# Gram products of a recommendation tower: one 32-column strip of the PE array per sample in place of one full-width product per four samples

## The chip, the cores and the metric

The program runs on one core of a Trainium2 chip. The time is the device time of one execution in microseconds (us). TensorE (PE) multiplies matrices: a weight load (PEld) puts the stationary operand into the 128x128 array, and a product streams the moving operand past it into PSUM. VectorE (DVE) and ScalarE (ACT) copy out of PSUM, GpSimd (POOL) issues the gathers, and SyncE (SP) the plain loads.

## The reference

Each of 512 samples looks up 26 embedding rows of 128 numbers and has one dense row. The 27 rows give a 27x27 matrix of dot products, the gram; its 351 entries above the diagonal and the dense row go through three layers. All is float32.

```
e = jnp.stack([tbl_0[ids[:, 0]], ..., tbl_25[ids[:, 25]]], axis=1)            # 512 x 26 x 128
combined = jnp.concatenate([e, r_dense_x[:, None, :]], axis=1)                # 512 x 27 x 128
interact = jnp.einsum('bfd,bgd->bfg', combined, combined)                     # 512 x 27 x 27
z = interact[:, _TRIU_I, _TRIU_J]                                             # 512 x 351
h = jnp.concatenate([z, r_dense_x], axis=1)
h = jnp.maximum(h @ W_top1 + b_top1, 0.0)
h = jnp.maximum(h @ W_top2 + b_top2, 0.0)
y = h @ W_top3
```

## The kernel before

The 512 samples are four tiles of 128, numbered t = 0 to 3. Everything is unrolled and synchronised by semaphores written out by hand; each engine works through one list of instructions in program order, and that list is the order of the work.

Six of the 26 tables (1000 rows each) are not gathered. DVE makes one-hot matrices of the ids (L526) and PE multiplies them with the table (`look_up`, L286 and L295), for tiles 0 and 1 at the start, and for tiles 2 and 3 in pieces between the other work of tiles 0 and 1. The other 20 rows of each sample come by 80 gathers on POOL (L259), one after the other in the order of tiles. PE transposes them in groups of four slots (`turn_group`, L323), and DVE and ACT move the groups into `xt` (`move_group`), which holds for each sample a block of 32 columns: 27 slots and 5 zero pads. There are two copies of `xt`, for even and odd tiles.

`grams(t)` (L326 to L349) then makes the products. One product takes four samples: its stationary operand is 123 neighbouring columns of `xt` (three blocks of 32 and 27 of the fourth), its moving operand the 4 x 27 = 108 slot columns of the same four. Of the 123x108 result only the four 27x27 blocks on the diagonal are wanted; they lie at partitions 0, 32, 64 and 96, each at another column range. A float32 product is two passes in the trace, each with a weight load and a product, so the 32 products of a tile are 64 of each. They come in four quarters q of eight products. A quarter fills two PSUM banks of `bank_g[q % 2]`, so quarters 2 and 3 must wait until quarters 0 and 1 have been moved out.

`move_gram` (L471) moves one 27-partition block of a quarter to `gram`, so a quarter is four copies of 27 partitions x 216 numbers. In tiles 0 to 2 ACT makes all four for q = 0, 1 and 2; in quarter 3 (which is moved in two halves, `move_last_grams`, L479) and in the whole of tile 3 DVE makes two of the four (`dve_takes_part`, L487). `fold` (L351) transposes `gram` in seven pieces once all four quarters are moved; `move_pairs`, `turn_pairs` (L367), layer 1 (L378, L391), layer 2 (L404) and layer 3 (L413) follow.

What PE does between `grams(t)` and `fold(t)` differs: in tiles 0 and 1 it is a look-up (L295, 16 passes), in tile 2 one group of transposes for tile 3, in tile 3 nothing.

```
for t in range(TILES):
    grams(t)
    if t < 2:
        look_up(1, 2 * t)
    if t == 2:
        turn_group(3, 0)
    fold(t)
```

Of the kernel before, what the change touches and what calls it, by code (L numbers as in the profile page):

```python
# [38 lines left out]
TILES = BATCH // P  # L39
FEATURES = 26  # L40
DIM = 128
SLOTS = FEATURES + 1
# [39 lines left out]
def dlrm_tower(nc, dense, ids, onehot_ids, tables, w1_pairs, w1_dense, b1, w2, b2, w3, out):  # L82
    with ExitStack() as ctx:
# [68 lines left out]
        gram_half_ready = sem("gram_half_ready")  # L152
# [111 lines left out]
        def _(pe):  # L264
            def look_up(u, k):
# [9 lines left out]
                if k == batch_tables(b)[0] and u == 1 and b > 0:  # L275

                    pe.wait_ge(xt_dve, groups_moved(1)[0])
                    pe.wait_ge(xt_act, groups_moved(1)[1])
                if u == 0 and k < WHOLE:
# [20 lines left out]
            def turn_group(t, g):  # L300
# [12 lines left out]
                if t == 0 and g == 5:  # L313

                    pe.wait_ge(embedded, BATCHES)
                for n, s in enumerate(group_slots(g)):
# [9 lines left out]
            def grams(t):  # L326
# [7 lines left out]
                for q in range(QUADS):  # L334
                    if q >= 2:

                        if t + 1 == TILES:
                            pe.wait_ge(gram_dve, t + q - 1)
                        pe.wait_ge(gram_act, QUADS * t + q - 1)
                    for n in range(RQ):  # L340
                        p0 = S * (q * RQ + n)
                        at = SLOTS * S * (n % GROUP)

                        mm = pe.matmul(bank_g[q % 2][0:FP * (S - 1) + SLOTS, n // GROUP, at:at + SLOTS * S],  # L344
                                       xt[t % 2].rearrange("d p f -> d (p f)")[:, FP * p0:FP * (p0 + S - 1) + SLOTS],
                                       xt[t % 2][:, p0:p0 + S, 0:SLOTS], start=True, stop=True)
                        if q == QUADS - 1 and n == GROUP - 1:
                            mm.then_inc(gram_half_ready, 1)
                    mm.then_inc(gram_ready, 1)  # L349

            def fold(t):  # L351

                pe.wait_ge(gram_dve, t + QUADS if t == TILES - 1 else t + 1)
                pe.wait_ge(gram_act, QUADS * t + QUADS)
# [63 lines left out]
            pe.wait_ge(pads_ready, 4)  # L418
# [52 lines left out]
        def move_gram(eng_copy, q, s, banks=range(2)):  # L471

            rows = slice(FP * s, FP * s + SLOTS)
            src = bank_g[q % 2][rows, banks[0]:banks[-1] + 1, 0:GROUP * S * SLOTS].rearrange("f b (r s g) -> f b r s g", r=GROUP, s=S)
            r0 = q * RQ + GROUP * banks[0]
            dst = gram[rows, :, r0:r0 + GROUP * len(banks)].rearrange("f g (b r) -> f b r g", b=len(banks))
            return eng_copy(dst, src[:, :, :, s, :])

        def move_last_grams(eng, eng_copy, t, quadrants):  # L479

            for bank, ready, count in ((0, gram_half_ready, t + 1), (1, gram_ready, QUADS * t + QUADS)):
                eng.wait_ge(ready, count)
                for s in quadrants:
                    last = move_gram(eng_copy, QUADS - 1, s, range(bank, bank + 1))
            return last

        def dve_takes_part(t, q):  # L487


            return q == QUADS - 1 or t == TILES - 1  # L490
# [23 lines left out]
        def _(dve):  # L514
# [33 lines left out]
            dve.memset(gram[:, :, :], 0.0).then_inc(pads_ready, 1)  # L548
# [10 lines left out]
            for t in range(TILES):  # L559
# [10 lines left out]
                for q in range(QUADS - 1):  # L570
                    if dve_takes_part(t, q):
                        dve.wait_ge(gram_ready, QUADS * t + q + 1)
                        move_gram(copy, q, 0)
                        move_gram(copy, q, 1).then_inc(gram_dve, 1)
                move_last_grams(dve, copy, t, range(2)).then_inc(gram_dve, 1)
# [125 lines left out]
```

## Time and profile before

| | |
|---|---|
| three timed runs | 143.67, 143.93, 144.00 us; median 143.93 us |
| the profiled execution: span from first to last instruction | 142.3 us |
| PE products, PE weight loads | 110.7 us (78%), 102.1 us (72%), 816 of each |
| DVE, ACT, POOL | 63.1 us (44%), 52.3 us (37%), 88.8 us (62%) |
| gram products L344 | 256 passes, 30.0 us |
| gram copies, ACT L606 and DVE L516 | 58 copies, 27.6 us; 22 copies, 8.5 us |
| gathers L259 | 80, 88.1 us |

The span starts at the first instruction; the timed runs hold some 1.6 us more, which lie outside it. A pass on PE overlaps the next weight load and the end of the pass before, so busy times of PE and PEld are not to be added, and the distance from one start to the next is what counts. Mean times of a helper's line (L606, L516, L323) mix shapes, so they are read by form below.

### The profile page before, as it was taken

The numbers are of one execution on the slowest core, as the hardware profiler recorded it, in microseconds if no ns is written. First come the engines' busy times: TensorE is split into PE (matmuls) and PEld (weight loads), VectorE is DVE, ScalarE is ACT, GpSimd is POOL, SyncE is SP. The second block draws the span as 40 slices with busy tenths as digits, with TensorE's granted clock in tenths as the row PEclk, the third lists the DMA queues.
The fourth block names the chain that finished last, engine by engine and source line by source line (L and its number), as shares of the span: only waits on it lengthen the run. The fifth ranks groups of instructions, "written<-read, shape, count | busy, mean of one in ns | idle before, by whom it ended". The sixth has DMA issues, their size and how long they took to land.

```text
span 142.3 us, 2109 instructions
## 1 busy us (share of the span) xinstructions
PE 110.7 (78%) x816; PEld 102.1 (72%) x816; DVE 63.1 (44%) x153; ACT 52.3 (37%) x132; POOL 88.8 (62%) x86
## 2 busy tenths in 40 slices
PE   0006928984657988699999799999988599997794
PEld 0005707864557977599989699999887599896692
DVE  6192270032948990951349843012403422367211
ACT  0000000015506339923153984013399522366311
POOL 1577787778887887877779977777777770000000
PEclk9999995999555699999999999999999999999999
DMA  6444444446995443112120011211111120000000
GB/s 63 133 165 143 158 160 159 159 164 192 231 242 145 137 158 110 54 45 58 55 55 23 0 40 52 60 55 55 55 48 44 55 60 18 0 5 0 0 0 1
DMA packets 6378, 11.95 MB, mean 84 GB/s; under 512 B 1965, under 2 KB 3977, under 8 KB 6264
## 3 DMA queue, kind: packets, MB, share of 16 engines
q1 hardware_dynamic: 3410, 6.06, 13.7%
q0 software_dynamic: 2560, 5.25, 13.0%
q10 hardware_dynamic: 399, 0.52, 2.2%
q8 instruction: 6, 0.10, 0.3%
q14 instruction: 3, 0.02, 0.1%
HBM read 11.82 MB, written 0.00 MB: 83 GB/s over the span
## 4 chain that ended last, share of the span: by engine, by line
PE 42%; DMA 25%; ACT 12%; SPq 10%; DVE 5%; issue 4%
DMA raw<-in_table 13%; DMA id_rows<-in_onehot_ids 11%; PE bank_m L391 10%; ACT gram L606 10%; PE bank_t L295 8%; PE bank_g L344 8%; SPq L229 7%; PE bank_g L404 5%; PE bank_g L357 2%; DVE onehot L526 2%; PE bank_t L323 2%; PE bank_m L378 2%; PE bank_g L367 2%; DVE xt L516 1%; ACT pairs L606 1%
## 5 line engine op out<-in xcount | busy, mean ns | idle before, releaser
L259 POOL DMA_INDIRECT x<-in_table,ids_sb x80 | 88.1, 1102 | 27.5 <-issue 24.1
L344 PE MATMUL bank_g<-xt 128*123 128x108 f32 x256 | 30.0, 275 | 3.3 <-ACT gram L606 2.2
L344 PEld LDWEIGHTS bank_g<-xt 128*123 128x123 f32 x256 | 28.3, 187 | 5.4 <-ACT gram L606 3.2
L606 ACT COPY gram<-bank_g 27x216 f32<-27x216 f32 (+1 forms) x58 | 27.6, 475 | 10.7 <-PE bank_g L344 9.9
L295 PE MATMUL bank_t<-onehot,table_hi 125*128 125x256 f32 x72 | 21.8, 331 | 7.6 <-DVE onehot L526 4.2
L286 PE MATMUL bank_t<-onehot,raw 125*128 125x256 f32 x48 | 15.6, 497 | 15.0 <-DVE onehot L526 11.8
L526 DVE TENSOR_SCALAR onehot<-id_rows,row_id 125x512 fp32r<-125x512 int32 (+1 forms) x56 | 21.3, 451 | 11.8 <-DMA id_rows<-in_onehot_ids 8.1
L286 PEld LDWEIGHTS bank_t<-onehot,raw 125*128 125x128 f32 x48 | 12.2, 260 | 17.8 <-issue 15.4
L295 PEld LDWEIGHTS bank_t<-onehot,table_hi 125*128 125x128 f32 x72 | 16.3, 226 | 8.7 <-DVE onehot L526 4.7
L295 PE MATMUL bank_t<-onehot,table_lo 125*128 125x256 f32 x72 | 21.0, 318 | 0.0
L295 PEld LDWEIGHTS bank_t<-onehot,table_lo 125*128 125x128 f32 x72 | 16.5, 229 | 0.0
L391 PE MATMUL bank_m<-zt,w1p_sb 105*128 105x128 f32 x128 | 15.1, 276 | 0.1
L391 PEld LDWEIGHTS bank_m<-zt,w1p_sb 105*128 105x128 f32 x128 | 14.6, 192 | 0.3 <-DVE zt L585 0.3
L516 DVE COPY gram<-bank_g 27x108 f32<-27x108 f32 (+1 forms) x22 | 8.5, 387 | 11.9 <-PE bank_g L344 11.7
L621 ACT ACT_TABLE_LOAD x1 | 1.3, 1283 | 31.6 <-DVE upper L537 31.6
L537 DVE TENSOR_SCALAR upper<-raw 125x1024 uint32<-125x1024 uint32 x6 | 4.3, 712 | 15.9 <-DMA raw<-in_table 15.9
L655 ACT ACTIVATE h<-bank_m,b_sb 128x128 f32<-128x128 f32 x8 | 2.5, 363 | 16.5 <-PE bank_m L391 16.5
L404 PE MATMUL bank_g<-h,w_sb 128*128 128x128 f32 x64 | 7.9, 277 | 0.0
L590 DVE TENSOR_SCALAR h<-bank_m,b_sb 128x128 f32<-128x128 f32 x8 | 2.4, 347 | 11.7 <-PE bank_m L391 11.7
L404 PEld LDWEIGHTS bank_g<-h,w_sb 128*128 128x128 f32 x64 | 7.5, 192 | 0.0
L542 DVE TENSOR_TENSOR table_lo<-raw,upper 125x1024 fp32r<-125x1024 f32 x6 | 7.3, 1221 | 0.1
L516 DVE COPY xt<-bank_t 128x512 f32<-128x512 f32 x5 | 3.5, 693 | 7.7 <-PE bank_t L323 7.7
(47 smaller groups left out, 87.6 us busy)
## 6 DMA issues: line engine op xcount, KB each, us to landing
raw<-in_table SPq DMA_DIRECT2D x6, 500.0 KB
x<-in_table,ids_sb POOLq DMA_INDIRECT x80, 2.8
w1p_sb<-in_w_pairs SPq DMA_DIRECT2D x1, 840.0 KB, 7.2
id_rows<-in_onehot_ids SPq DMA_DIRECT2D x1, 750.0 KB
w_sb<-in_w SPq DMA_DIRECT2D x1, 512.0 KB, 9.9
id_rows<-in_onehot_ids SPq DMA_DIRECT2D x1, 500.0 KB
dense_sb<-in_dense ACTq DMA_DIRECT2D x1, 256.0 KB, 7.7
w1d_sb<-in_w_dense SPq DMA_DIRECT2D x1, 256.0 KB, 9.7
```

Source lines behind the costliest of these rows:

```text
L229: sp.dma_start(raw[k][:, :], tables[f].rearrange("(p c) d -> p (c d)", c=RC)).then_inc(table_loaded[k], 16)
L259: pool.indirect_dma_start(x[t % 2][:, s - K, :], None, tables[f][:, :], bass.IndirectOffsetOnAxis(ap=ids_sb[:, t, f:f + 1], axis=0)).then_ ...
L286: mm = pe.matmul(out, raw[k][:, c * DIM:(c + 1) * DIM], onehot[n % 2].bitcast(F32)[:, k % 2, c, :], start=(c == 0), stop=(c == RC - 1))
L295: mm = pe.matmul(out, table[k][:, c * DIM:(c + 1) * DIM], onehot[n % 2][:, k % 2, c, :], start=(c == 0 and part == 0), stop=(c == RC - 1 a ...
L344: mm = pe.matmul(bank_g[q % 2][0:FP * (S - 1) + SLOTS, n // GROUP, at:at + SLOTS * S], xt[t % 2].rearrange("d p f -> d (p f)")[:, FP * p0: ...
L391: mm = pe.matmul(bank_m[n // 2][:, (n % 2) * P:(n % 2 + 1) * P], w1p_sb[:, j, n * P:(n + 1) * P], zt[:, :, j, :], start=False, stop=(j == ...
L404: mm = pe.matmul(bank_g[0][:, m, 0:P], w2_sb[:, n, m * P:(m + 1) * P], h1[:, n, :], start=(n == 0), stop=(n == C1 - 1))
L516: return dve.tensor_copy(o, i)
L526: dve.tensor_scalar(onehot[n % 2][:, i:i + len(ks), c, :], id_rows[:, ks[0]:ks[0] + len(ks), u * PAIR * P:(u + 1) * PAIR * P], row_id[0:RP ...
L537: dve.tensor_scalar(upper[n % 2].bitcast(U32)[:, :], raw[k].bitcast(U32)[:, :], HIGH_BITS, None, ALU.bitwise_and).then_inc(upper_ready, 1)
L542: dve.tensor_tensor(table_lo[k][:, :], raw[k][:, :], upper[n % 2][:, :], ALU.subtract).then_inc(lo_ready, 1)
L606: return act.copy(o, i)
```

## The change

The gram of each sample is a product of its own. The stationary operand is the sample's block of 32 columns (pads included), the moving operand its 27 slots. The four samples of one group p = 4r + a go to output partitions 32a to 32a + 31, that is into four column strips of the array, and to the same columns of PSUM. A tile has 128 such products (256 passes) in place of 32 (64 passes). A quarter of 32 samples now fills 216 columns of one bank on all 128 partitions, so each of the four quarters has a bank of its own, PE no longer waits inside `grams(t)`, and a quarter is moved by one copy of 128 partitions x 216 numbers: q = 0 and 2 by ACT, q = 1 and 3 by DVE, in every tile. The source is read with a stride of 27, and `gram` is written in runs of eight. The zeroing of `gram` at the start goes, and two waits on `dense_moved` are added before instructions of PE that reuse a bank.

```
-                for q in range(QUADS):
-                    if q >= 2:
-                        if t + 1 == TILES:
-                            pe.wait_ge(gram_dve, t + q - 1)
-                        pe.wait_ge(gram_act, QUADS * t + q - 1)
-                    for n in range(RQ):
-                        p0 = S * (q * RQ + n)
-                        at = SLOTS * S * (n % GROUP)
-                        mm = pe.matmul(bank_g[q % 2][0:FP * (S - 1) + SLOTS, n // GROUP, at:at + SLOTS * S],
-                                       xt[t % 2].rearrange("d p f -> d (p f)")[:, FP * p0:FP * (p0 + S - 1) + SLOTS],
-                                       xt[t % 2][:, p0:p0 + S, 0:SLOTS], start=True, stop=True)
-                        if q == QUADS - 1 and n == GROUP - 1:
-                            mm.then_inc(gram_half_ready, 1)
+                    for r in range(RQ):
+                        for a in range(S):
+                            p = S * (q * RQ + r) + a
+                            mm = pe.matmul(bank_g[q // 2][FP * a:FP * a + FP, q % 2, SLOTS * r:SLOTS * (r + 1)],
+                                           xt[t % 2][:, p, :], xt[t % 2][:, p, 0:SLOTS], start=True, stop=True)
                     mm.then_inc(gram_ready, 1)
...
-                pe.wait_ge(gram_dve, t + QUADS if t == TILES - 1 else t + 1)
-                pe.wait_ge(gram_act, QUADS * t + QUADS)
+                pe.wait_ge(gram_dve, QUADS // 2 * (t + 1))
+                pe.wait_ge(gram_act, QUADS // 2 * (t + 1))
...
+        def move_gram(eng, eng_copy, done, t, q):
+
+            eng.wait_ge(gram_ready, QUADS * t + q + 1)
+            src = bank_g[q // 2][:, q % 2, 0:SLOTS * RQ].rearrange("p (r g) -> p g r", g=SLOTS)
+            eng_copy(gram[:, :, RQ * q:RQ * (q + 1)], src).then_inc(done, 1)
...
-            dve.memset(gram[:, :, :], 0.0).then_inc(pads_ready, 1)
...
+                for q in range(1, QUADS, 2):
+                    move_gram(dve, copy, gram_dve, t, q)
...
+                for q in range(0, QUADS, 2):
+                    move_gram(act, copy, gram_act, t, q)
```

On PE, from the products of tile 2 (t = 2, `xt0`) to its `fold` (L357 before, L350 after; L323 and L325 are the group of tile 3). Before:

```order
L344 MATMUL bank_g0<-xt0 123x108 [waits embedded,xt_act,xt_dve]
L344 MATMUL bank_g0<-xt0 123x108 x7
L344 MATMUL bank_g1<-xt0 123x108 x8
L344 MATMUL bank_g0<-xt0 123x108 [waits gram_act]
L344 MATMUL bank_g0<-xt0 123x108 x7
L344 MATMUL bank_g1<-xt0 123x108 [waits gram_act]
L344 MATMUL bank_g1<-xt0 123x108 x7
L323 MATMUL bank_t0<-ident,x1 128x128 [waits landed1_6]
L323 MATMUL bank_t0<-ident,x1 128x128 [waits landed1_7]
L323 MATMUL bank_t0<-ident,x1 128x128 [waits landed1_8]
L323 MATMUL bank_t0<-ident,x1 128x128 [waits landed1_9]
L357 MATMUL bank_g0<-ident,gram 128x128 [waits gram_act,gram_dve]
```

The same stretch of PE after:

```order
L340 MATMUL bank_g0<-xt0 32x27 [waits embedded,xt_act,xt_dve]
L340 MATMUL bank_g0<-xt0 32x27 x63
L340 MATMUL bank_g1<-xt0 32x27 x64
L325 MATMUL bank_t0<-ident,x1 128x128 [waits landed1_6,dense_moved]
L325 MATMUL bank_t0<-ident,x1 128x128 [waits landed1_7]
L325 MATMUL bank_t0<-ident,x1 128x128 [waits landed1_8]
L325 MATMUL bank_t0<-ident,x1 128x128 [waits landed1_9]
L350 MATMUL bank_g0<-ident,gram 128x128 [waits gram_act,gram_dve]
```

The 32 products with two waits among them have become 128 with none; the order around them stands, and `dense_moved` is added to the first transpose.

On ACT, the moves of tile 2 from the last ones of `xt` to the first of `pairs`. Before:

```order
L606 COPY dense_t<-bank_t 128x128
L606 COPY gram<-bank_g 27x8x27 [waits gram_ready]
L606 COPY gram<-bank_g 27x8x27 x3
L606 COPY gram<-bank_g 27x8x27 [waits gram_ready]
L606 COPY gram<-bank_g 27x8x27 x3
L606 COPY gram<-bank_g 27x8x27 [waits gram_ready]
L606 COPY gram<-bank_g 27x8x27 x3
L606 COPY gram<-bank_g 27x4x27 [waits gram_half_ready]
L606 COPY gram<-bank_g 27x4x27
L606 COPY gram<-bank_g 27x4x27 [waits gram_ready]
L606 COPY gram<-bank_g 27x4x27
L606 COPY pairs<-bank_g 128x4x16 [waits fold_ready]
```

The same stretch of ACT after:

```order
L579 COPY xt<-bank_t 128x128x4 [waits group_ready]
L579 COPY xt<-bank_g 128x128x4 [waits group_ready]
L579 COPY xt<-bank_t 128x128 [waits group_ready]
L579 COPY dense_t<-bank_t 128x128
L579 COPY gram<-bank_g 128x27x8 [waits gram_ready] x2
L579 COPY pairs<-bank_g 128x4x16 [waits fold_ready]
```

Sixteen copies of 27 partitions on ACT (and four on DVE) have become two on ACT and two on DVE, of 128 partitions each.

## Rows read from the trace of the kernel before

**Rows 1.** The page: span, and the granted clock of TensorE in 40 slices.
```profile
span 142.3 us, 2109 instructions
...
PEclk9999995999555699999999999999999999999999
```

**Rows 2.** Chain that ended last, in time: start us, us, what.
```profile
60.34 2.18 PE bank_t L295 x16
...
81.28 1.97 PE bank_g L344 x16
...
101.37 1.98 PE bank_g L344 x16
...
103.37 0.52 ACT gram L606
...
111.17 0.14 issue
111.31 0.97 PE bank_g L357 x7
...
122.39 5.42 PE bank_g L344 x48
...
130.44 0.97 PE bank_g L357 x7
```

**Rows 3.** Timeline: start us, us, engine, operation, count, idle before and its releaser.
```profile
50.80 3.69 PE L344 MATMUL bank_g<-xt 128*123 128x108 f32 x32 [0.69 <-DVE xt L516]
...
74.11 0.30 PEld L413 LDWEIGHTS bank_m<-h,w_sb 128*1 128x1 f32 x4 [0.16 <-issue]
...
74.11 0.60 PE L413 MATMUL bank_m<-h,w_sb 128*1 128x128 f32 x4
...
74.85 3.51 PEld L344 LDWEIGHTS bank_g<-xt 128*123 128x123 f32 x32 [0.45 <-DVE xt L516]
...
74.96 6.39 DVE L526 TENSOR_SCALAR onehot<-id_rows,row_id 125x512 fp32r<-125x512 int32 x16
...
83.00 0.19 PEld L295 LDWEIGHTS bank_t<-onehot,table_hi 125*128 125x128 f32 x1
...
100.91 0.34 ACT L606 COPY dense_t<-bank_t 128x128 f32<-128x128 f32 x1
...
120.45 0.91 PEld L323 LDWEIGHTS bank_t<-ident,x 128*128 128x128 f32 x8
...
133.79 3.65 PEld L391 LDWEIGHTS bank_m<-zt,w1p_sb 105*128 105x128 f32 x32 [0.27 <-DVE zt L585]
```

**Rows 4.** Groups by form, PE and PEld: busy us, mean ns, idle us before.
```profile
L344 PE MATMUL bank_g<-xt 128*123 128x108 f32 x256 | 30.0, 275 | 3.3 <-ACT gram L606 2.2 <-DVE xt L516 0.7
...
L344 PEld LDWEIGHTS bank_g<-xt 128*123 128x123 f32 x256 | 28.3, 187 | 5.4 <-ACT gram L606 3.2 <-DVE xt L516 2.2
...
L413 PEld LDWEIGHTS bank_m<-h,w_sb 128*1 128x1 f32 x16 | 0.9, 82 | 1.2 <-issue 0.5 <-ACT h L660 0.4 <-DVE h L596 0.2
```

**Rows 5.** Groups by form, ACT.
```profile
L606 ACT COPY gram<-bank_g 27x216 f32<-27x216 f32 x42 | 22.1, 527 | 10.4 <-PE bank_g L344 9.9
```

**Rows 6.** Groups by form, DVE.
```profile
L526 DVE TENSOR_SCALAR onehot<-id_rows,row_id 125x256 fp32r<-125x256 int32 x16 | 5.0, 389 | 2.9 <-DMA id_rows<-in_onehot_ids 2.9
...
L516 DVE COPY xt<-bank_t 128x512 f32<-128x512 f32 x5 | 3.5, 693 | 7.7 <-PE bank_t L323 7.7
...
L516 DVE COPY gram<-bank_g 27x216 f32<-27x216 f32 x6 | 3.1, 521 | 3.1 <-PE bank_g L344 3.1
...
L585 DVE COPY zt<-bank_g 105x256 f32<-105x256 f32 x4 | 1.7, 424 | 4.8 <-PE bank_g L367 4.8
...
L548 DVE MEMSET gram<- 128x864 f32 x1 | 0.8, 778 | 0.1
```

**Rows 7.** Line L259, the gathers: durations, first and last start, time to landing.
```profile
L259 POOL DMA_INDIRECT x<-in_table,ids_sb x80: 940/944/7037, 4.9 to 116.2; - x80
...
DMA to landing us min/median/max: 2.4/2.8/8.6
```

More of the change, by code:

```diff
@@ L151, in dlrm_tower @@
         gram_ready = sem("gram_ready")
-        gram_half_ready = sem("gram_half_ready")
         gram_dve, gram_act = sem("gram_dve"), sem("gram_act")
@@ L278, in look_up @@
                     pe.wait_ge(xt_act, groups_moved(1)[1])
+                    pe.wait_ge(dense_moved, 2)
                 if u == 0 and k < WHOLE:
@@ L315, in turn_group @@
                     pe.wait_ge(embedded, BATCHES)
+                if (t, g) == (3, 0):
+                    pe.wait_ge(dense_moved, 3)
                 for n, s in enumerate(group_slots(g)):
@@ L417, in _ @@
             pe.wait_ge(const_ready, 2)
-            pe.wait_ge(pads_ready, 4)
+            pe.wait_ge(pads_ready, 3)
             for k in range(K):
@@ L469, in move_group @@
                          group_bank(t, g)[:, (n - 1) * P:n * P].rearrange("d (r s) -> d s r", s=S)).then_inc(dense_moved, 1)
[L471 to L490, printed above, removed]
+        def move_gram(eng, eng_copy, done, t, q):
+            eng.wait_ge(gram_ready, QUADS * t + q + 1)
+            src = bank_g[q // 2][:, q % 2, 0:SLOTS * RQ].rearrange("p (r g) -> p g r", g=SLOTS)
+            eng_copy(gram[:, :, RQ * q:RQ * (q + 1)], src).then_inc(done, 1)
         def move_pairs(eng_copy, b):
@@ L569, in _ @@
                         make_onehots(1, batch_tables(b))
[L570 to L575, printed above, removed]
+                for q in range(1, QUADS, 2):
+                    move_gram(dve, copy, gram_dve, t, q)
                 if t == 1:
@@ L624, in _ @@
             act.dma_start(dense_sb[:, :, :], dense_tiles).then_inc(dense_loaded, 16)
-            act.wait_ge(pads_ready, 4)
+            act.wait_ge(pads_ready, 3)
             copy_upper(0)
@@ L638, in _ @@
             for t in range(TILES):
-                for q in range(QUADS - 1):
-                    act.wait_ge(gram_ready, QUADS * t + q + 1)
-                    for s in (range(2, S) if dve_takes_part(t, q) else range(S)):
-                        last = move_gram(copy, q, s)
-                    last.then_inc(gram_act, 1)
-                move_last_grams(act, copy, t, range(2, S)).then_inc(gram_act, 1)
+                for q in range(0, QUADS, 2):
+                    move_gram(act, copy, gram_act, t, q)
                 act.wait_ge(fold_ready, 2 * t + 2)
```

## Prediction

> **What bounds the kernel now.** I read the page's head first: a span of 142.3 us, and a clock row that stands at its top level in every slice from the fifteenth on, at 50 us [rows 1], so all grams run at 2.4 GHz. The median of the timed runs is 143.93 us; the 1.6 us more lie outside the span, and I carry every change of the span over to the median.
>
> Then the chain of waits, in time [rows 2]. Up to 60 us it belongs to loads, and ends on one-hot matrices: the look-up behind the grams of tile 0 starts at 60.34. From there it is PE nearly throughout, with one gap: in tile 2 it passes from the products (from 101.37) to ACT's copies of gram (from 103.37) and returns to PE only at 111.31, for fold. Tile 1 has such copies too, but fold stands behind a look-up there and PE is not idle. So there are four stretches to price, each from the first gram product to the first work of PE that needs it done:
>
> - tile 0: 50.80 to the look-up at 60.34, 9.54 us, set by the one-hots and not by the products [rows 2, 3];
> - tile 1: 74.85 to the look-up's weight load at 83.00, 8.15 us [rows 3]; the chain stands on its last 16 passes from 81.28 [rows 2];
> - tile 2: 101.37 to fold at 111.31, 9.94 us; tile 3: 122.39 to fold at 130.44, 8.05 us [rows 2].
>
> The third view is the timeline of PE and its weight loads. In tile 1, 32 weight loads of 123 columns take 3.51 us [rows 3] and one lasts 187 ns [rows 4], so a pass follows a pass after (3510 - 187) / 31 = 107.2 ns. 64 such passes are 6.9 us a tile; the rest of the three stretches is waiting for copies.
>
> **The change part by part.**
>
> *Products.* 64 passes a tile go, 256 come, of 32 columns in the stationary operand and 27 in the moving one. No row shows such a pass, so I bound p, the time from one to the next. Products: L413 streams 128 columns four times in 0.60 us behind weights of one column [rows 3]; with some 0.275 us for the last [rows 4], a step is 108 ns, 0.85 ns a column, so 27 columns are 23 ns. Weights: a load of 1 column lasts 82 ns, one of 123 lasts 187 ns [rows 4], so a column is 0.86 ns; 91 columns fewer than 123 take 78 ns off the 107.2, which leaves 29 ns. That the load and not the product sets the pace of L344 is seen in L391: 128 columns give (3650 - 192) / 31 = 111.5 ns (192 by the same slope), 4.3 ns more for 5 columns [rows 3]. So if weight loads go on passing one after the other under the products, p is 29 ns. I take 30, a nanosecond for changing the strip. The ends are 23 ns (loads of different strips side by side, only the products in a row) and 29 + 23 = 52 ns (no load beside a product).
>
> The Trainium skill ("TensorE: Matmul & The Clock Gate", section LDWEIGHTS) has a load last its columns divided by 1.2, in ns. That is 0.83 ns a column, a little under the 0.86 of the rows; an estimate by that page takes 75.8 ns off and leaves 31.4 ns, by which the sum below would be 0.4 us in place of 1.5. The measured slope decides here.
>
> *Copies.* The sixteen to twenty copies of a tile become four. Only the last one, DVE's, lies between the last product and fold; the others run beside the products (a quarter then takes 64 x 30 ns = 1.9 us of PE, a copy less than a third of it). 216 numbers written with a wide stride take DVE 521 ns and ACT 527 [rows 5, 6]; the new copy writes runs of eight, as the copies of xt write runs of four. DVE takes 693 ns for 512 and 424 for 256 numbers [rows 6], 1.05 ns each, so 216 are 0.38 us. The ends are 0.38 and 0.52 us; the nearer rows are those that write in runs. If it is 0.52, tiles 2 and 3 lose 0.14 us each.
>
> *Waits and switches.* Inside grams PE waits no longer. The added waits for dense_moved cost nothing: that copy ends at 100.91 + 0.34 = 101.25 for tile 2, ahead of its products [rows 2, 3], and comes as early in tile 1; behind the waiting instruction stands only the work that follows the grams on PE. Where PE goes to narrow weights (L413, one column) it idles 0.16 us [rows 3]; I allow as much when it comes back from strips. In tile 2 the transposes behind the products take that, beside the last copy.
>
> *Zeroing.* DVE's 0.78 us at the start go, but DVE then waits 2.9 us for the id rows [rows 6], so this is worth nothing; without that cover it would be 0.78 us at most.
>
> *The sum.* From the first product's start to the last's is 255p. A last product of 27 columns ends 0.275 - 81 x 0.00085 = 0.20 us later [rows 4]; copy 0.38, handing over 0.14 and 0.03 [rows 2] make fold start at 255p + 0.75; the look-up of tile 1 at 255p + 0.20. With p = 0.030 the first is 8.40, the second 7.85 us.
>
> - tile 0: the products end at about 58.7, and DVE's two copies come behind the one-hots, under the look-up: 0 (the cover, up to 60.34, is gone at p = 36.6 ns);
> - tile 1: 8.15 - 7.85 = 0.30 us won (DVE's one-hots end at 81.35 [rows 3], so its copies are done before fold);
> - tile 2: 9.94 - 8.40 = 1.54 us won; tile 3: 8.40 - 8.05 = 0.35 us lost.
>
> Together 1.49 us, or as a formula 24.44 - 0.765p (p in ns): span 140.8, median 142.4 us. It is a difference of large terms: break-even is at p = 31.9, and 1 ns is 0.77 us. What is late next is the gather: the last starts at 116.2 and lands 2.4 to 2.8 us later, 118.6 to 119.0 [rows 7]. Its transpose is the last of eight that begin at 120.45, at about 121.2 [rows 3], 1.2 us ahead of the grams of tile 3. These can therefore not begin before 119.8 to 120.2, and tiles 1 and 2 together can give at most 2.2 to 2.6 us; 1.84 fits.
>
> **The rivals.**
>
> *Strips side by side: faster still.* Weight loads of different strips overlap, and p falls to the products' 23 ns. Tile 1 would give 2.1 and tile 2 3.3 us; the gathers cut this to 2.2 to 2.6. Tile 3 gives 8.05 - 6.62 = 1.4. Together 3.6 to 4.0 us: 139.9 to 140.3. For it: four strips have separate columns. Against it: both passes of a sample go to the same strip, one behind the other, and in every row of the trace PE spaces loads of one kind evenly.
>
> The Trainium skill ("TensorEngine Tiling (Array Packing)", Key Properties) says that different tiles can execute weight loads and matmuls in parallel; by that rule this rival holds. The same page (Instruction Overhead) gives each matmul about 60 cycles whatever its size, at 2.4 GHz an estimate of 25 ns, which would stop the fall at 25. No row of this trace shows either.
>
> *Short passes don't overlap: slower.* The place is the queue of L340: a load of 32 columns is too short, or bound to the product before it, to be hidden, and each pass takes load and product in turn, 52 ns. 24.44 - 0.765 x 52 = -15.3 us, and tile 0 no longer fits under its cover: 255 x 0.052 + 0.20 - 9.54 = 3.9 us more. 143.9 + 19.3 = 163 us. It decides from p = 32 on; at 40 ns it is 6.2 + 0.9, so 151 us. For it: four times the instructions, where the shortest step the trace shows is 107 ns; a fixed cost of a few ns per pass, invisible there, is enough. Against it: the loads of one column at L413 are wholly hidden under their products [rows 3]. A clock that falls to 1.2 GHz in the grams would double p and end here as well; it stood at 2.4 under L344 [rows 1].
>
> *The narrow products pay for the full array.* Then p stays at 107 ns, and the sum is -57.4 - 17.9: about 219 us. L413's load of 82 against 187 ns speaks against it.
>
> **How the numbers follow.** The forecast, p from 29 to 33 ns, 0.42 (its own range 141.7 to 144.7 us; 0.33 of it faster, 0.06 same, 0.03 slower). Strips side by side 0.17. Passes that don't overlap, wholly or in part, 0.38 (with 0.02 of it near the break-even), full array 0.03. A measurement tells about 0.2%, 0.3 us, from no change. So faster 0.50, same 0.08, slower 0.42. The range reaches down to the strips' price, 139.8, and up to p = 45 ns: 24.44 - 34.4 = -10 and 2.1 for tile 0, 156 us; what lies above is some 0.15.
>
> **What would show it.** Products L340: 1024 passes, and the weight loads of a tile spaced 30 ns (7.9 us from first to last). Spacing of 23 shows the first rival, 40 or more the second; even spacing of load, product, load without overlap would be its mark. Copies of gram: sixteen, DVE near 0.38 us. Fold of tile 2 and of tile 3 about 8.4 us after their first products, ACT gone from the chain there, and the look-up of tile 0 still at 60.3. If the gathers cut in, PE waits for DMA x in the transposes of tile 3. I am wrong if p is off by more than 2 ns, whichever the rest.

## The result and the profile after

The kernel after takes 139.09 us (median of four runs, 138.77 to 140.40), the kernel before 143.80 us beside it (143.35 to 144.00): a ratio of 0.9699, 95% interval 0.9649 to 0.9749. A second measurement gave 139.14 us (six runs) and 0.9701 (0.966 to 0.9741). So it is 4.7 us faster, where 1.5 us were forecast. (Medians are over all runs; ratios are taken between runs of one state, fast or slow, so the two need not agree to the last digit.) The profiled execution took 138.77 us, with a span of 137.0 us against 142.3 before [rows 1].

The head of the page after: the span, and TensorE's granted clock in 40 slices.

```profile
span 137.0 us, 3580 instructions
...
PEclk9999995599995995555999995999999999995599
```

Before, the clock stood at the top from 50 us on [rows 1]; now it falls again at 51, 82 and 123 us. The first of these falls lies in the grams of tile 0, 0.9 us behind their start (a row by stretches: busy us and count of PE, PEld, DVE, ACT, POOL, then the granted clock, DMA share and GB/s):

```profile
51.00:54.00 3.00, 2.69 (x171) 2.40 (x158) 1.65 (x2) 0.68 (x2) 2.39 (x3) 0.51 0.47 152
```

The groups by form (busy us, mean ns of one, idle us before), which answer to [rows 4 to 6]:

```profile
L340 PE MATMUL bank_g<-xt 128*32 128x27 f32 x1024 | 13.9, 202 | 9.6 <-issue 6.5 <-DVE xt L494 2.2
L340 PEld LDWEIGHTS bank_g<-xt 128*32 128x32 f32 x1024 | 11.9, 116 | 12.1 <-issue 7.7 <-DVE xt L494 3.7
...
L494 DVE COPY gram<-bank_g 128x216 f32<-128x216 f32 x8 | 2.9, 378 | 8.5 <-PE bank_g L340 8.5
L579 ACT COPY gram<-bank_g 128x216 f32<-128x216 f32 x8 | 2.7, 339 | 11.7 <-PE bank_g L340 11.7
```

1024 passes are busy for 13.9 us where 256 were for 30.0, and the idle time ahead of them has a new first name, "issue" with 6.5 us: PE stood still with nothing that the profile shows to wait for. The timeline of PE (start us, us, line, operation, count, idle before) shows where:

```profile
76.12 3.02 PE L340 MATMUL bank_g<-xt 128*32 128x27 f32 x228
80.84 0.44 PE L340 MATMUL bank_g<-xt 128*32 128x27 f32 x28 [1.70 <-issue]
...
101.14 2.94 PE L340 MATMUL bank_g<-xt 128*32 128x27 f32 x193
105.07 0.98 PE L340 MATMUL bank_g<-xt 128*32 128x27 f32 x63 [1.00 <-issue]
...
117.95 2.14 PE L340 MATMUL bank_g<-xt 128*32 128x27 f32 x224
121.96 0.45 PE L340 MATMUL bank_g<-xt 128*32 128x27 f32 x32 [1.87 <-issue]
```

The last pass of a row lasts 0.20 us, so in tile 3 a pass follows a pass after (2140 - 200) / 223 = 8.7 ns; in tiles 1 and 2 it is 12.4 and 14.3 ns. Once in each of these tiles PE then stops for 1.0 to 1.9 us; in tile 0 it does so for 1.74. With the stop, the first start lies 4.96, 4.71 and 4.26 us ahead of the last, on average 18.2 ns a pass.

The chain that ended last, in time (start us, us, what), answers to [rows 2]:

```profile
59.05 3.78 PE bank_t L295 x16
...
81.28 3.35 PE bank_t L295 x16
...
85.73 1.92 PE bank_t L295 x16
...
106.84 1.00 PE bank_g L350 x7
...
110.37 3.69 PE bank_m L384 x32
...
122.92 1.77 PE bank_g L350 x7
...
127.90 4.44 PE bank_m L384 x32
```

From these starts and those of before [rows 2, 3] the gain can be laid out without a remainder:

| stretch | before, us | after, us | won, us |
|---|---|---|---|
| start to the look-up of tile 0 | 60.34 | 59.05 | 1.29 |
| from there to the grams of tile 1 | 14.51 | 17.07 | -2.56 |
| grams of tile 1 to the look-up behind them | 8.15 | 5.16 | 2.99 |
| from there to the grams of tile 2 | 18.37 | 19.86 | -1.49 |
| grams to fold, tile 2 | 9.94 | 5.70 | 4.24 |
| fold of tile 2 to the grams of tile 3 | 11.08 | 11.11 | -0.03 |
| grams to fold, tile 3 | 8.05 | 4.97 | 3.08 |
| fold of tile 3 to the end | 11.86 | 14.08 | -2.22 |

The three gram stretches gave 10.3 us, and 6.3 us were lost behind the grams of tiles 0, 1 and 3. These are the places where the clock is low: the look-up takes 3.78 and 3.35 us where the same 16 passes take 1.92 at 85.73; fold of tile 3 takes 1.77 against 1.00 in tile 2, layer 1 (L384) 4.44 against 3.69.

### The profile page after: what moved, and what is told of

Same layout as the page of the kernel before. It is cut to its first block, busy times and chain, and to the rows that moved or that the text cites. A ratio compares the mean times of both kernels' runs of the same rounds, so it can differ in the third digit from the quotient of the medians.

```text
span 137.0 us, 3580 instructions
## 1 busy us (share of the span) xinstructions
PE 100.0 (73%) x1584; PEld 90.8 (66%) x1584; DVE 56.7 (41%) x138; ACT 27.5 (20%) x82; POOL 85.7 (63%) x86
## 3 DMA queue, kind: packets, MB, share of 16 engines
q0 software_dynamic: 2560, 5.25, 14.3%
q1 hardware_dynamic: 3410, 6.06, 14.1%
## 4 chain that ended last, share of the span: by engine, by line
PE 47%; DMA 25%; SPq 11%; issue 7%; DVE 6%; ACT 2%
DMA raw<-in_table 14%; DMA id_rows<-in_onehot_ids 11%; PE bank_m L384 11%; PE bank_t L295 11%; PE bank_g L340 7%; SPq L228 7%; PE bank_g L397 5%; PE bank_g L350 4%; PE bank_m L371 2%; DVE onehot L504 2%; PE bank_t L325 2%; PE bank_g L360 2%; DVE xt L494 2%; ACT pairs L579 1%; PE bank_g L325 1%
## 5 line engine op out<-in xcount | busy, mean ns | idle before, releaser
L258 POOL DMA_INDIRECT x<-in_table,ids_sb x80 | 85.1, 1064 | 27.6 <-issue 23.5
L286 PE MATMUL bank_t<-onehot,raw 125*128 125x256 f32 x48 | 16.7, 523 | 14.7 <-DVE onehot L504 11.5
L286 PEld LDWEIGHTS bank_t<-onehot,raw 125*128 125x128 f32 x48 | 12.9, 275 | 17.8 <-issue 15.1
L340 PE MATMUL bank_g<-xt 128*32 128x27 f32 x1024 | 13.9, 202 | 9.6 <-issue 6.5
L340 PEld LDWEIGHTS bank_g<-xt 128*32 128x32 f32 x1024 | 11.9, 116 | 12.1 <-issue 7.7
L384 PE MATMUL bank_m<-zt,w1p_sb 105*128 105x128 f32 x128 | 15.9, 285 | 0.0
L384 PEld LDWEIGHTS bank_m<-zt,w1p_sb 105*128 105x128 f32 x128 | 15.5, 202 | 0.0
L579 ACT COPY pairs<-bank_g 32x24 f32<-32x24 f32 (+4 forms) x24 | 4.0, 204 | 25.1 <-PE bank_g L350 25.0
L563 DVE TENSOR_SCALAR h<-bank_m,b_sb 128x128 f32<-128x128 f32 x8 | 2.4, 346 | 12.8 <-PE bank_m L384 12.8
L494 DVE COPY pairs<-bank_g 128x16 f32<-128x16 f32 (+5 forms) x24 | 3.9, 191 | 7.5 <-PE bank_g L350 7.4
L494 DVE COPY gram<-bank_g 128x216 f32<-128x216 f32 x8 | 2.9, 378 | 8.5 <-PE bank_g L340 8.5
```

What stands on the lines that cost most here:

```text
L258: pool.indirect_dma_start(x[t % 2][:, s - K, :], None, tables[f][:, :], bass.IndirectOffsetOnAxis(ap=ids_sb[:, t, f:f + 1], axis=0)).then_ ...
L286: mm = pe.matmul(out, raw[k][:, c * DIM:(c + 1) * DIM], onehot[n % 2].bitcast(F32)[:, k % 2, c, :], start=(c == 0), stop=(c == RC - 1))
L340: mm = pe.matmul(bank_g[q // 2][FP * a:FP * a + FP, q % 2, SLOTS * r:SLOTS * (r + 1)], xt[t % 2][:, p, :], xt[t % 2][:, p, 0:SLOTS], start ...
L384: mm = pe.matmul(bank_m[n // 2][:, (n % 2) * P:(n % 2 + 1) * P], w1p_sb[:, j, n * P:(n + 1) * P], zt[:, :, j, :], start=False, stop=(j == ...
L494: return dve.tensor_copy(o, i)
L579: return act.copy(o, i)
```

## The experiments

Two questions were open: what sets the pace of the passes, and what the stop and the low clock are.

**One strip at a time.** Eight samples of one strip in a row, then the next strip; nothing else changed.

```
-                    for r in range(RQ):
-                        for a in range(S):
+                    for r, a in [(r, a) for a in range(S) for r in range(RQ)]:
```

> The changed kernel with one edit: within a quarter the eight samples of one strip come one behind the other, then those of the next strip. Same products, same instructions, same copies. Theory A (the passes are quick because four neighbours go to four strips, whose weight loads and products run side by side): with the neighbour in the same strip a pass follows a pass after 29 to 32 ns, as one load behind the other gives; a tile's 256 passes take about 7.8 us from first to last start, in place of 4.3 to 6.0, and with 256 instructions in 3.8 us there is no stall inside the grams, or one under 0.5 us. Theory B (a load of 32 columns and a product of 27 are short whatever the strip): 9 to 12 ns as in the changed kernel, and its stalls of 1 to 2 us stay. Time by A: tile 1 by 2.5 us later and tiles 2 and 3 by about 3 us each, some 147 us; by B 139.

Measured: 140.46 us in one run (before: 143.97). Its timeline of PE in tile 2:

```profile
101.19 6.79 PE L340 MATMUL bank_g<-xt 128*32 128x27 f32 x256
```

(6790 - 190) / 255 = 25.9 ns a pass, under what was worked out ahead for passes that follow one another, with no stop (tile 1 takes 0.2 us longer) and no low clock behind tiles 1 to 3. So the pace of 8.7 to 14 ns comes from changing the strip at each sample: within one strip the passes follow one another, between strips they don't. The Trainium skill ("TensorE: Matmul & The Clock Gate", LDWEIGHTS) gives a load its columns divided by 1.2, in ns; 32 columns are 26.7 by it, an estimate, and this run agrees within a nanosecond.

The time expected for it, some 147 us, was missed by 6.5. The three gram stretches are only 1.6 to 2.3 us longer than in the kernel after, not 2.5 to 3, and from fold of tile 3 to the end it is 11.9 us in place of 14.1, with the clock up.

**Two strips in turn.** Strips 0 and 1 alternate, then 2 and 3.

```
+                    for r, a in [(r, a) for h in (0, 2) for r in range(RQ) for a in (h, h + 1)]:
```

> The changed kernel with the samples of two strips in turn (strips 0 and 1, then 2 and 3). By A the overlap goes with the number of strips in turn: half of the 30 ns of one strip, so about 15 ns a pass and 3.8 us a tile without stalls; 256 instructions take 1.9 us then, so a stall of about 1 to 1.5 us stays. By B 9 to 12 ns, nothing changes. Time by A about 140 to 141 us, by B 139.

Measured: 137.13 us in one run, where 140 to 141 were expected. In tile 3:

```profile
117.93 3.17 PE L340 MATMUL bank_g<-xt 128*32 128x27 f32 x224
122.32 0.69 PE L340 MATMUL bank_g<-xt 128*32 128x27 f32 x32 [1.21 <-issue]
```

(3170 - 193) / 223 = 13.3 ns, half of 25.9. The stop comes after the same 224 passes. Nothing was won in the grams (4.9 us against 4.3 in the kernel after), and yet the run is 2 us shorter: the clock stayed up behind tiles 1 and 3. The gain is that behind tile 3, 11.9 us from fold to the end in place of 14.1; the grams of tile 3 begin at 117.93, as in the kernel after.

**The code shifted.** 32 transposes that nobody reads stand on PE at the start.

```
+            for _ in range(32):
+                pe.transpose(bank_m[1][:, 0:P], ident[:, :], ident[:, :])
```

> The changed kernel with 32 idle transposes (64 instructions on PE) put ahead of the first look-up, where PE waits for the first table anyway. In the changed kernel PE stands still inside each grams once, for 1.0 to 2.0 us, behind 229, 228, 193 and 224 of the 256 passes of tiles 0 to 3. Theory C (PE waits for its code, which comes in pieces of 256 instructions): the stalls come 32 passes earlier in every tile, behind 197, 196, 161 and 192. Theory D (it is the clock, a full queue, a semaphore or the copies): they stay where they were. Time by both within 0.5 us of 139.1.

Measured: 137.08 us in one run. The timeline of tile 3:

```profile
117.20 1.87 PE L340 MATMUL bank_g<-xt 128*32 128x27 f32 x192
121.30 0.74 PE L340 MATMUL bank_g<-xt 128*32 128x27 f32 x64 [2.23 <-issue]
```

The stop comes after 192 passes in place of 224, in tiles 1 and 2 after 196 and 161 in place of 228 and 193: 32 passes earlier each time. So it hangs on the place in PE's list and not on the data or on the banks. A pass is two instructions (a load and a product), and in the trace of the kernel after the stops have 705, 1473, 2241 and 3009 instructions of PE ahead of them, 768 = 3 x 256 apart. PE runs out of code, and the trace shows the code coming. Between 118 and 122 us a single DMA packet moves, on the queue for instructions:

```profile
q8 instruction: 1, 0.02, 1.8%
```

It holds 16384 bytes, starts at 119.58 and takes 1.12 us; PE, which stopped at 120.09, goes on at 121.96, 1.26 us behind its end. The stops of tiles 0 to 2 end 1.3 to 1.5 us behind such a packet too. PE passes the place 256 instructions ahead of the stop at 118.78, so this code took 3.2 us to come and 1.1 us to use up; in tiles 0 to 2 it took 3.4 to 3.7. With one strip 256 instructions last 3.3 us, and there PE has no stop.

The Trainium skill ("Runtime: NRT & Kernel Launch", Instruction fetch mechanics) says that code comes in blocks of 256 instructions, with which the stops agree, and that crossing a block is mostly hidden, from which they differ: 1.0 to 2.2 us here, once a tile.

The time expected (within 0.5 us of 139.1) was missed by 2.0: from fold of tile 3 to the end it is 12.8 us in place of 14.1, as the clock was down there for less long.

**Half of the products.** Every second group of four samples is left out, so half of the gram is missing from the output.

```
-                    for r in range(RQ):
+                    for r in range(0, RQ, 2):
```

> The changed kernel with every second group of four products left out (the copies and all else stay; half of the gram is not computed). 128 passes are 256 instructions a tile, so at most one piece of code ends inside a grams. By C there is no stall in any tile and the 128 passes take 1.1 to 1.6 us; by D a stall stays. On the clock, which in the changed kernel falls to 1.2 GHz right behind the grams of tiles 0, 1 and 3: if it is the standstill inside the grams that lets it fall, it stays at 2.4 GHz behind tiles 1 and 3; if it is the narrow products themselves, it falls all the same. Time 133 to 136 us with the clock up, about 2 us more with it down.

Measured: 132.71 us in one run. Tiles 1 and 3, the look-up and fold of tile 1:

```profile
76.40 1.84 PE L340 MATMUL bank_g<-xt 128*32 128x27 f32 x128
79.78 0.39 PE L295 MATMUL bank_t<-onehot,table_hi 125*128 125x256 f32 x1 [1.54 <-DVE onehot L504]
...
83.53 1.76 PE L350 MATMUL bank_g<-ident,gram 128*128 128x128 f32 x7 [0.83 <-DVE gram L494]
...
117.22 1.34 PE L340 MATMUL bank_g<-xt 128*32 128x27 f32 x128
```

256 instructions a tile pass without a stop, which fits the reading above. The clock fell behind tile 1 all the same (fold at 83.53 takes 1.76 us), and not behind tile 3. So the fall does not need the stop for code. But PE stood still here too, 1.54 us ahead of the look-up, for DVE's one-hots; whether a standstill or the narrow products let the clock fall, this run can't tell.

**Wide products.** Each pass streams the 108 slots of four samples, not 27; the strips and their order stay. Three quarters of each result are not wanted and are written over the others.

```
...
-  xt[t % 2][:, p, :], xt[t % 2][:, p, 0:SLOTS], start=True, stop=True)
+  xt[t % 2][:, p, :], xt[t % 2][:, g0:g0 + S, 0:SLOTS], start=True, stop=True)
```

> The kernel after with a moving operand of four samples (108 columns) in each of its passes in place of one sample's 27; weights, strips and the order of the passes stay as they are, so three quarters of what comes out is not wanted and the gram of the output is not the reference's. Theory A (products in the four strips run side by side): a product of 108 columns holds its strip for about 0.85 x 108 = 92 ns, four strips at once, so a pass follows a pass after about 23 to 28 ns and a tile's products take 6 to 7 us, as with one strip at a time and 27 columns. Rival (the products follow one another and are only cheap): 92 ns from pass to pass, 23 us a tile, and more than 200 us in all. Theory C (PE waits for its code when 512 instructions pass too fast): at 23 to 28 ns no standstill of 1 us or more within the grams. On the clock: if it is the narrow products that let it fall behind tiles 1 and 3, it stays at 2.4 GHz there in this kernel; if it falls there too, how wide the products are does not decide it.

Measured: 140.11 us in one run. Tile 2:

```profile
102.08 6.16 PE L341 MATMUL bank_g<-xt 128*32 128x108 f32 x256
```

(6160 - 260) / 255 = 23.1 ns for a product of 108 columns, which takes 0.85 x 108 = 92 ns when it follows another through the whole array, as worked out for L413 from [rows 3, 4]. 92 / 4 = 23: products in four strips run side by side, all four at once. This is the lower end of what Theory A expected, and the rival, 92 ns from pass to pass, has fallen. The Trainium skill ("TensorEngine Tiling (Array Packing)", Key Properties) says that different tiles can execute weight loads and matmuls in parallel, and this run agrees. There was no stop, and no low clock behind tiles 1 to 3.

**Two strips, in six runs.** The kernel of the second experiment.

> The order of two strips in turn once more, timed in rounds, since one look gave 137.1 us where the kernel after has 139.1. Theory: the clock is up at 2.4 GHz behind tiles 1 and 3 more often than in the kernel after, and this is worth some 2 us: 136.8 to 137.6 us, a ratio to the kernel before near 0.955. Rival: the one look was a lucky draw of how the loads fell, and the median lies at 138.5 to 139.5 as the kernel after's does.

Measured: 137.22 us (136.45 to 139.94), ratio 0.954 (0.9501 to 0.9578). The interval lies below both of the kernel after. Rows by stretches: first the kernel after, the grams of tiles 1 and 3 each with what comes behind,

```profile
76.00:81.20 5.20, 3.23 (x256) 2.81 (x256) 5.20 (x15) 0.68 (x2) 4.59 (x3) 1.00 0.15 41
81.20:85.00 3.80, 3.80 (x26) 3.75 (x20) 2.37 (x7) 0.00 (x0) 3.19 (x3) 0.58 0.14 33
...
117.90:122.30 4.40, 2.48 (x256) 2.38 (x256) 0.68 (x2) 0.68 (x2) 0.00 (x0) 1.00 0.02 4
122.50:130.00 7.50, 6.72 (x32) 6.45 (x33) 1.76 (x8) 1.37 (x7) 0.00 (x0) 0.54 0.01 2
```

and the same of this one:

```profile
75.30:80.60 5.30, 3.86 (x256) 3.77 (x256) 5.30 (x15) 0.68 (x2) 4.69 (x3) 1.00 0.11 31
80.60:84.40 3.80, 3.80 (x40) 3.76 (x34) 3.02 (x13) 0.72 (x5) 3.19 (x3) 1.00 0.14 39
117.10:122.20 5.10, 3.75 (x256) 3.64 (x256) 0.65 (x2) 0.68 (x2) 0.00 (x0) 1.00 0.01 3
122.20:130.00 7.80, 6.45 (x60) 6.02 (x55) 2.39 (x10) 1.37 (x7) 0.00 (x0) 1.00 0.01 2
```

A clock of 0.58 and 0.54 behind the grams in the one, 1.00 in the other: in the second row PE finishes 26 products in 3.8 us, here 40. That the slower pace of two strips is what keeps the clock up behind tiles 1 and 3 fits all four profiles in which nothing else of PE's order was changed (two so far and two below). But why it does was not shown, and a rival stands: with two strips the stops in tiles 1 and 3 are shorter as well, 1.2 to 1.8 us, against 1.7 to 2.2 where the clock fell behind a stop. No run parts the two.

The chain of this run shows a new end of the wait ahead of tile 3:

```profile
113.47 2.48 DMA x<-in_table,ids_sb
...
116.00 0.34 PE bank_t L325
```

Here it is the last gather that releases the grams of tile 3. So of the 2.1 us by which the grams of tile 2 begin earlier than in the kernel after, 0.8 are left at those of tile 3. Of the 2.3 us between the two spans, 2.2 lie behind fold of tile 3, in the clock there.

**Other work between the quarters.** In the kernel after, PE does other work between quarters 1 and 2 of the grams: 12 look-up passes in tile 1, the transposes for tile 3 in tile 2, the dense part of layer 1 in tiles 2 and 3.

```
+                    if q == 1:
+                        between(t)
...
+                if t == 1:
+                    look_up(1, 2, range(0, 6))
+                if t == 2:
+                    turn_group(3, 0)
+                if t >= 2:
+                    pe.wait_ge(y_done, t)
+                    layer_1_dense(t, range(C1))
```

> The kernel after with other work of PE put between the second and the third quarter of the grams: 12 of the 16 look-up passes in tile 1, the transposes for tile 3 and the dense part of layer 1 in tile 2, the dense part of layer 1 in tile 3. Theory C (PE waits for its code, and the code goes on coming while PE does other work): the standstill of tile 2 (1.0 to 1.2 us) goes, that of tile 3 (1.4 to 2.1 us) shrinks by the length of the inserted work, some 0.9 us, and the time falls by 1 to 2 us, to 137 to 138 us. Rival (a standstill has a fixed length, whatever stands ahead of it): standstills of 1 to 2 us stay in all tiles, and the time is 138.5 to 139.5 us.

Measured: 139.49 us (137.34 to 141.39), ratio 0.9619 (0.9572 to 0.9665). Tile 3:

```profile
118.80 1.31 PE L340 MATMUL bank_g<-xt 128*32 128x27 f32 x128
121.13 0.94 PE L340 MATMUL bank_g<-xt 128*32 128x27 f32 x86
123.05 0.57 PE L340 MATMUL bank_g<-xt 128*32 128x27 f32 x42 [0.98 <-issue]
```

The stop shrank from 1.87 to 0.98 us, by some of the 1.1 us of inserted work, and that of tile 2 from 1.00 to 0.34: code goes on coming while PE does something else. But the time did not follow: the interval of the ratio overlaps that of the kernel after, and the expected 137 to 138 us was missed. The profiled run, at 140.67 us one of the longer ones, waited for the last gather (115.23 + 2.41), and layer 1 behind tile 3 ran at 1.2 GHz, 6.62 us where it was 4.44.

**Both together.**

> Both together: other work between the quarters as in the run before, and two strips in turn. If the two gains have different causes (code, and the clock), they add: 135.5 to 136.5 us. If both come from the same thing, it is no faster than the better of the two alone, about 137 us.

Measured: 140.49 us (138.37 to 142.61), ratio 0.9698 (0.9649 to 0.9746): slower than two strips alone and no better than the kernel after, so both expected times, 135.5 to 136.5 and about 137 us, were missed. The chain behind tile 3, in a run of 140.74 us:

```profile
127.08 0.38 ACT zt L631
...
127.59 6.72 PE bank_m L396 x32
```

No stop was left in tiles 2 and 3 of the profiled run. But with the dense part gone from behind the pairs, PE stood idle for 1.22 and 0.55 us there, as in the run before, and layer 1 came at the low clock, 2.9 us longer than the 3.81 of the run with two strips alone. The work that was moved to hide one wait had been covering another.

**One break among the one-hots.** This goes to the gathers. In every profile with a gather of over 4 us, that gather stands beside DVE's row of 16 one-hots in tile 1 and ends 0.1 to 0.8 us behind it. In two profiles (one strip, the code shifted) all gathers beside the same row came through, at 1.2 to 1.3 us each. POOL in the kernel after (start us, us):

```profile
76.90 1.25 POOL L258 DMA_INDIRECT x<-in_table,ids_sb  x1 [0.31 <-issue]
78.45 4.44 POOL L258 DMA_INDIRECT x<-in_table,ids_sb  x1 [0.30 <-issue]
```

and DVE:

```profile
76.23 6.54 DVE L504 TENSOR_SCALAR onehot<-id_rows,row_id 125x512 fp32r<-125x512 int32 x16
```

The kernel is the one with two strips, and DVE's first copy of gram in tile 1 parts the one-hots.

```
-                    for b in range(1, BATCHES):
-                        make_onehots(1, batch_tables(b))
+                    make_onehots(1, batch_tables(1))
+                    move_gram(dve, copy, gram_dve, 1, 1)
+                    make_onehots(1, batch_tables(2))
...
```

> Two strips in turn, and DVE's row of 16 one-hots in tile 1 is cut in two: its copy of gram for quarter 1, which reads PSUM, stands between the two batches of eight. Theory D (a gather on POOL that meets the one-hots waits until DVE does something else; in the profiles so far it lasted 4.4 to 7.0 us and ended with the last one-hot): no gather longer than about 3.6 us, the last gather starts by 112.5 us, the grams of tile 3 begin 0.5 to 1.0 us earlier than in the run before with two strips (there at 117.11, with PE waiting 0.97 us for a gathered row), and the time is 136.2 to 137.0 us. Rival (the long gather has to do with the data or the queue, not with DVE): a gather of 4 to 7 us stays, and the time is 137.2 us as before.

Measured: 136.23 us (135.76 to 139.92), ratio 0.9459 (0.9431 to 0.9488), the fastest of all, below the interval of two strips alone (0.9501 to 0.9578). POOL:

```profile
77.79 1.28 POOL L258 DMA_INDIRECT x<-in_table,ids_sb  x1 [0.30 <-issue]
79.37 3.85 POOL L258 DMA_INDIRECT x<-in_table,ids_sb  x1 [0.30 <-issue]
```

The time came as expected, the reason only in part. A gather still met the second batch and took 3.85 us (3.6 at most were expected), and the last gather started at 113.49, as in the profile of two strips (113.47). One profile of each can't show where the 1.0 us of the medians comes from; that it is the shorter longest gather is argued.

**Four breaks.** A quarter of that copy after every fourth one-hot.

```
+                    for j in range(4):
+                        make_onehots(1, batch_tables(1 + j // 2), range(4 * (j % 2), 4 * (j % 2) + 4))
+                        if j == 0:
+                            dve.wait_ge(gram_ready, QUADS + 1 + 1)
+                        src = bank_g[0][:, 1, 2 * SLOTS * j:2 * SLOTS * (j + 1)].rearrange("p (r g) -> p g r", g=SLOTS)
+                        last = copy(gram[:, :, RQ + 2 * j:RQ + 2 * j + 2], src)
...
```

> The same with four breaks: after every fourth one-hot of tile 1 DVE makes a quarter of its copy of quarter 1 (54 numbers), the first after waiting for the products. Theory D: no gather longer than about 2.5 us, the last gather starts by 112 us, the grams of tile 3 begin at about 116 us as PE's own work allows; DVE's copies end some 0.4 us later, which the look-up behind the grams of tile 1 just covers; 136.0 to 136.8 us. Rival: long gathers stay, and the time is 137.2 to 137.6 us.

Measured: 136.88 us (136.11 to 137.91), ratio 0.9519 (0.948 to 0.9559). POOL:

```profile
76.67 2.31 POOL L258 DMA_INDIRECT x<-in_table,ids_sb  x1 [0.30 <-issue]
79.28 1.25 POOL L258 DMA_INDIRECT x<-in_table,ids_sb  x1 [0.30 <-issue]
```

and DVE:

```profile
76.52 1.64 DVE L504 TENSOR_SCALAR onehot<-id_rows,row_id 125x512 fp32r<-125x512 int32 x4
78.38 0.22 DVE L494 COPY gram<-bank_g 128x54 f32<-128x54 f32 x1 [0.23 <-PE bank_g L340]
78.52 1.89 DVE L504 TENSOR_SCALAR onehot<-id_rows,row_id 125x512 fp32r<-125x512 int32 x4
```

This profile bears out Theory D (a gather that meets the one-hots waits until DVE does something else): the gather that met the one-hots came through behind DVE's first break, after 2.31 us, and the four one-hots behind the break took 1.89 us in place of 1.64, so each of the two waits for the other. That no gather was longer could be chance in a single profile, as two without breaks had none either. The last gather started at 112.40 (by 112 was expected) and no longer released tile 3. The price was mis-sized: the copies end later than the look-up covers, and fold of tile 1 waits for them (7.88 us from the first gram to fold, 7.35 with two strips alone). The grams of tile 3 began at 117.94, not at 116; 1.1 us of that is older, as the grams of tile 1 began at 76.40 in place of 75.34, behind a fold of tile 0 at the low clock (1.70 us, 0.93 there). The Trainium skill ("SBUF — State Buffer", SBUF: two separate sides) tells of a port pair that DVE (in some of its modes) and GpSimd can hold only in turn, each for a whole instruction while the other is blocked. The two durations above agree with a wait in turn; that a gather waits through a row of up to 16 instructions of DVE, as in the other profiles, is more than the one instruction of the page.

**The kernel after once more**, beside these two.

> The kernel after once more, beside the two above. If the length of the one long gather and the clock behind tiles 1 and 3 vary from run to run as in the profiles so far, its times spread over 2 us about 139.1; if that first measurement stands, the two above are faster than it by 2 to 3 us, outside its spread.

Measured: 139.14 us (136.38 to 140.70), a spread of 4.3 us and not 2, whose shortest run lies among those with breaks. That run has a mean granted clock of 0.924, the other five 0.876 to 0.888, and the profile is of the shortest; its stretches behind the grams of tiles 1 and 3:

```profile
80.40:84.00 3.60, 3.60 (x20) 3.59 (x18) 2.65 (x8) 0.00 (x0) 3.16 (x2) 0.53 0.09 23
...
122.30:130.00 7.70, 6.39 (x53) 6.07 (x54) 2.39 (x10) 1.37 (x8) 0.00 (x0) 1.00 0.01 2
```

The clock fell behind tile 1 as before, but not behind tile 3, where 53 products pass in 7.7 us in place of 32 in 7.5. Fold of tile 3 starts at 122.74 (122.92 in the first profile), and from there to the end of the span it is 11.9 us in place of 14.1: 2.2 of the 2.4 us between the two executions. So it is the clock behind tile 3 that sets these two apart, although PE's stop in tile 3 was as long (1.91 us and 1.87).

## Why the prediction was wrong, point by point

**The step that failed is the pace p.** "If weight loads go on passing one after the other under the products, p is 29 ns. I take 30." Measured are 8.7 ns in tile 3 and 12 to 14 in tiles 1 and 2. The condition was false: in strips used in turn, loads and products run side by side (one strip 25.9, two 13.3 ns, and 23.1 for products of 92). This is the rival "strips side by side", given 0.17. Even its 23 ns was too long, since it still let the products go one behind the other; the wide products show that they don't. That its price, 139.9 to 140.3 us, lies near the measured 139.1 is luck: it adds up 3.6 to 4.0 us, where the gram stretches gave 10.3 and 6.3 were lost behind them. The argument against it ("PE spaces loads of one kind evenly") rested on rows that all use the whole array, and so could say nothing about strips; nor did it matter that both passes of a sample go to one strip, since two strips already halve the pace. The Trainium skill ("TensorEngine Tiling (Array Packing)", Instruction Overhead) gives each matmul about 60 cycles, at 2.4 GHz an estimate of 25 ns; as a least distance between passes it does not hold here, at 8.7 ns.

**The serial case was mis-sized too**, 25.9 against 29 ns: a slope times the difference in columns, taken off a large number, kept an offset (that this is the reason is argued); in proportion, 107.2 x 32 / 123 is 27.9.

**The formula held.** 24.44 - 0.765p with the 18.2 ns measured from first to last, stop included, gives 10.5 us; the stretches gave 10.3. The miss in the time is thus small beside its parts: in the span, 8.8 us more than forecast came from the pace and the look-up of tile 0 came 1.3 earlier, and 6.3 were lost behind the grams. So the copies, the hand-over and the stage bounds were right, one by one: DVE's copy takes 378 ns against 0.38 us; the added waits on dense_moved show in no row of idle time; from the last product's start (122.21) to fold of tile 3 (122.92) it is 0.71 us against 0.75.

**A wait took the place of the pace.** The stop for code, 1.0 to 1.9 us in each of tiles 1 to 3, was in no term and no rival. Nowhere in the trace of before does PE work through 512 instructions in a few microseconds.

**What follows the grams was costed at nothing and lost 6.3 us.** The prediction took the clock as given, at 2.4 GHz from 50 us on, and named its fall only as part of the rival with slow passes. In tiles 1 and 3 it falls behind the grams, in tile 0 already in them (at 51.05), and the loss (2.6, 1.5 and 2.2 us by the table) is paid by the look-up, fold and layer 1. The look-up of tile 0 itself started at 59.05, not 60.3, as its one-hots came earlier; that start lies between 59.05 and 60.46 in the profiles.

**The cap by the gathers** (grams of tile 3 not before 119.8) was right as a mechanism and wrong in its place. They began at 117.95, when PE came to them: the last gather had started at 113.2 and not at 116.2 [rows 7]. One gather of 7.04 us in the trace of before [rows 7], which I took for fixed, took 4.44 here; 2.6 of the 3.0 us are that. With two strips the gather does end the wait, at 115.95. Built on the last start alone, this cap held back the rival's price as well: the longest duration in [rows 7] should have been looked up before a bound was built on the last start.

**Copies and zeroing** as forecast: ACT's copies of gram have left the chain in tile 2, and the sixteen copies are busy for 5.6 us where eighty were for 36.1.

## What to carry to other kernels

Narrow products in different column strips of the array, issued in turn, cost a fraction of the same products in one strip: measure one strip, and divide by the strips in turn until something else binds. Here that was the supply of instructions, and what followed came at a low clock, so the shortest distance between passes was worth giving up: two strips in turn were slower in the grams and by the medians 2 us faster in all. It is no gain over each run of the kernel after: the one whose clock stayed up behind tile 3 took 136.38 us. And a bound taken from a transfer's last start is only as good as the longest stall ahead of it in the same queue.

## What the runs showed of the hardware that was not expected

- Float32 passes with 32 columns of weights and 27 moving ones: 25.9 ns apart in one strip, 13.3 in two, 8.7 in four at best; 108 moving columns in four strips 23.1 ns. With four strips the pace is 8.7 to 9.1 ns where no gather lands beside it (tile 3, and tile 1 of the last run, where POOL stood in one gather of 6.8 us) and 12 to 16 where gathers run. Why was not tried.
- PE stops for 1.0 to 2.2 us at a fixed place in its list when it uses up code faster than it comes: 256 instructions took 3.1 to 3.7 us to come, and PE went on 1.2 to 1.5 us behind the end of a 16384-byte packet on the instruction queue. At 23 to 26 ns a pass, and with 256 instructions a tile, there was no such stop in tiles 1 to 3.
- The granted clock fell to 1.2 GHz behind the grams of tile 1 or 3 in each profile with four strips in turn at 27 columns and PE's order else unchanged (the kernel after twice, the code shifted, half of the products), at differing places; it did so in none with one strip, with two strips alone, or with wide products. With work between the quarters it fell only at 126.7 (126.9 with two strips besides), where PE had stood idle for 1.22 us after fold. In tile 0 it fell in all twelve profiles of the kernel after and its variants, at 51 to 60 us, whatever the order of strips. What decides it is open.
- A gather on POOL took 0.94 us alone, 1.2 to 1.3 beside one-hots of DVE when it came through, and up to 7.0 us when it didn't.
